# Low parts of the opening batch's two products ahead of the statistics of the next two batches, in an eight-core four-layer attention kernel

## The chip, the cores and the metric

The kernel runs on all eight cores of one Trainium2 chip, with the same program on every core and four of the 32 batches on each. The metric is the device time in microseconds of the slowest core. A core has five engines with a queue each: TensorE (PE; its weight loads are listed as PEld), VectorE (DVE), ScalarE (ACT), GpSimd (POOL) and SyncE (SP), which issues most of the DMAs.

## The reference

Four cross-attention layers run one after the other on `x` (32 batches, 128 x 512) with a context `ctx_2048` of the same shape. The first, layer 0, is where the change lies:

```
def _inorm(x):  # mean and variance over the 512 columns
    return (x - m) * rsqrt(v + EPS)
Mn = Wn @ _inorm(x_c) + bn
Mm = Wm @ _inorm(x_s) + bm
A  = softmax(Mn^T Mm, axis=-1)        # 512 x 512 for each batch
Ml = Wl @ x_s + bl
Mo = Ml A^T
x  = Wo @ Mo + bo + x_c
```

Here `x_c` is `x` and `x_s` the context. Layer 1 is grouped attention with a layer norm behind it, layer 2 attention over a normalised context with a gate, and layer 3 attention over context and `x` followed by an MLP of width 2048. Nothing in layers 1 to 3 is touched.

## The kernel before

The work is laid out in slots, one for each softmax tile of 128 queries. Layer 0 has 16 tiles on a core, four for each of its batches 0 to 3, in slots -16 to -1. The tables below count them from 0, so key -2 of the changed table is slot -18 and key -1 is slot -17, both ahead of the first tile. Layers 1 to 3 follow with 80 more tiles. Every engine walks over the same slots and issues, for each, what its own code says; an engine works through its queue in the order of issue. The loops are written out by hand, so the order in which one engine meets its waits is the order of the code and of the tables.

In layer 0 a batch goes this way. VectorE takes the statistics of the context rows (w = 0) and of the `x` rows (w = 1) in `column_variance`: a 512-wide BN_STATS, an aggregate and one or two small TENSOR_SCALARs. GpSimd raises the variance to the power -0.5 (`column_root`). VectorE (for batch 0) or ScalarE (`column_norm`, which the table calls "norm") normalises: on ScalarE that is a small ACTIVATE that makes the shift and a 512-wide one that makes `xn` or `cn`. TensorE makes the products Mm and Mn from `cn` and `xn`. ScalarE rounds each product into its high part (line 917) and VectorE takes what is left as the low part (line 1073, called `l_Mm_lo` and `l_Mn_lo` in the trace). The scores of a tile are three products (lines 779, 782 and 785): high by high, high by the low part of Mm, and the low part of Mn by high. VectorE takes the maxima of the scores (line 1058), ScalarE the exponentials with their sum (line 932), VectorE the reciprocal of the sum (line 1141), GpSimd the scaling (line 1293), and TensorE turns the tile (line 820) and weighs the values with it (line 830).

Within a slot VectorE issues, in this order: the maxima of the slot's tile, the reciprocal of the tile before it, a turned tile to be copied, the low parts of the products made in the slot, a weight to be rounded, and then what `L0_NORMS` lists for the slot. ScalarE issues a turned tile, the exponentials of the slot's tile, the high parts of the products, and then the norms that `L0_NORMS` lists. So on ScalarE both norms of batch 1 (key -1) stand ahead of the exponentials of the first tile. TensorE issues the scores of the slot's tile, then weighing, then turned tiles and new products. Products of batch 0 are made in slot -17; those of batch 1 in slot -14, behind the scores of the third tile.

Of the kernel before, what the change touches and what calls it, by code (L numbers as in the profile page):

```python
# [170 lines left out]
class Core:  # L171
# [55 lines left out]
    def plan_stream(self):  # L227
# [30 lines left out]
        for name in ("o3", "up0", "up1", "down0", "up2", "down1", "up3", "down2", "down3"):  # L258
# [4 lines left out]

L0_MASKS = (10, 19, 21)

L0_NORMS = {-2: [("stats", 1, 0), ("stats", 1, 1), ("stats", 2, 0)], -1: [("norm", 1, 1), ("stats", 2, 1), ("norm", 1, 0)],
            2: [("norm_by_dve", 2, 1), ("norm", 2, 0)], 4: [("stats", 3, 0)], 5: [("stats", 3, 1)], 6: [("norm", 3, 0)], 7: [("norm", 3, 1)]}


# [96 lines left out]
def at(session, slot):  # L366
    return (FIRST[session] if session >= 0 else -L0_TILES) + slot
# [119 lines left out]
def layers(core, out):  # L487
# [15 lines left out]
    for e, slots in NORMS.items():  # L503
        for slot, what in zip(slots, ("stats", 0, 1)):
            norms.setdefault(at(*slot), []).append((what, e))
    shifts = [(b, w) for slot in L0_NORMS.values() for what, b, w in slot if what == "norm"]
    out_slot = {job[1] * G + job[2]: s for s, at_slot in jobs.slots.items() for job in at_slot if job[0] == "o"}
    normed_units = [u for u in range(UNITS) if SESSIONS[u // G][0] != 2]

    with ExitStack() as stack:  # L510
# [393 lines left out]
        def _(act):  # L904
# [104 lines left out]
            for s in range(-L0_TILES - 2, SLOTS):  # L1009
# [10 lines left out]
                for job in jobs.slots.get(s, []):  # L1020
                    if job[0] != "t":
                        keep(job)
                for what, b, w in L0_NORMS.get(s + L0_TILES, []):
                    if what == "norm":
# [10 lines left out]
        def _(dve):  # L1035
# [192 lines left out]
            for s in range(-L0_TILES - 2, SLOTS):  # L1228
# [35 lines left out]

                for what, b, w in L0_NORMS.get(s + L0_TILES, []):
                    if what == "stats":
# [21 lines left out]
        def _(pool):  # L1288
            def normalise(t):
                H = heads(t)  # L1290
                pool.wait_ge(recip_done, nth(t))
                p = probs[:, t % RING, :].rearrange("p (h k) -> p h k", h=H)
                pool.tensor_tensor(p, p, recip[:, t % RING, 0:H].unsqueeze(2).to_broadcast([P, H, BANK // H]), ALU.mult).then_inc(scaled, 1)  # L1293
# [38 lines left out]
            for s in range(-L0_TILES - 2, SLOTS):  # L1332
                for t in tile_at(s, 1):
                    normalise(t)
                for what, b, w in L0_NORMS.get(s + L0_TILES, []):
                    if what == "stats":
# [81 lines left out]
```

## Time and profile before

| | |
|---|---|
| time before, median of 3 runs | 408.64 us (408.09 to 409.56) |
| time of the profiled execution | 408.58 us |
| span of its slowest core (core 2) | 406.7 us |
| spans of the eight cores | 401.5 to 406.7 us |
| busy, share of the span: PE, DVE, ACT, POOL | 94%, 65%, 56%, 59% |

The page and the rows are of the slowest core, core 2, unless another core is named; times are microseconds from the start of that core's span. The time of an execution lies 1.9 us above the span of its slowest core. Start times of consecutive rows can lie closer together than their durations, since an engine starts an instruction while the last results of the one before it are still being written.

### The profile page before, as it was taken

Reading aid. Unit: us, or ns where it says so; the run is one execution under the profiler, and the core shown is the slowest. Engines: PE = TensorE matmul, PEld = TensorE weight load, DVE = VectorE, ACT = ScalarE, POOL = GpSimd, SP = SyncE. Lnnn points to the kernel's source line nnn. Section 1 sums busy time; section 2 is a strip of 40 time slices with the busy share of each in tenths; the row PEclk is TensorE's granted clock in tenths of the full one; section 3 lists DMA queues with packets and bytes.
Section 4 is the critical chain, followed back from the end, with each engine's and each line's share of the span. In section 5 each row is a group of like instructions: output and inputs, shape, how many; then the busy total and the mean of one; then the engine's idle time right before and its main releaser. Section 6 shows DMA issues by size and latency. Waiting matters only on the chain.

```text
span 406.7 us, 9365 instructions; the slowest of 8 cores (401.5 to 406.7 us)
## 1 busy us (share of the span) xinstructions
PE 382.7 (94%) x3276; PEld 323.5 (80%) x3276; DVE 264.5 (65%) x1044; ACT 227.0 (56%) x758; POOL 238.4 (59%) x218
## 2 busy tenths in 40 slices
PE   5799999798999998989999999999999999999996
PEld 4456778587887797778898889887778998989885
DVE  3786655878899779747523756577695599591302
ACT  2669537889896867577616566659375341111100
POOL 3457873859875455887703643987887555852000
PEclk9899999899999999999999999999999999999999
DMA  7501737113311000242310100311302033330002
GB/s 208 187 2 52 193 106 157 52 54 106 110 50 53 2 2 2 103 184 105 116 40 2 54 0 2 106 56 52 131 2 83 24 105 103 105 104 2 0 2 103
DMA packets 9518, 29.65 MB, mean 73 GB/s; under 512 B 1152, under 2 KB 1280, under 8 KB 9472
## 3 DMA queue, kind: packets, MB, share of 16 engines
q1 hardware_dynamic: 9328, 29.04, 22.2%
q8 instruction: 27, 0.44, 0.4%
q14 instruction: 19, 0.16, 0.1%
q10 hardware_dynamic: 144, 0.02, 0.0%
HBM read 28.00 MB, written 1.05 MB: 71 GB/s over the span
## 4 chain that ended last, share of the span: by engine, by line
PE 73%; POOL 9%; DVE 7%; issue 6%; ACT 3%; DMA 1%; DVEq 0%; ACTq 0%; POOLq 0%
PE t_mm L72 14%; PE t_mm L74 14%; PE t_mm L73 13%; PE t_mm L820 8%; PE t_sc L810 3%; POOL w_lo L165 3%; POOL t_probs L1293 3%; PE t_sc L72 3%; PE t_sc L74 3%; PE t_sc L73 3%; PE t_o L864 2%; PE t_o L830 2%; DMA stage<-in_ctxT 1%; POOL cT_lo L165 1%; ACT t_probs L990 1%
## 5 line engine op out<-in xcount | busy, mean ns | idle before, releaser
L1293 POOL TENSOR_TENSOR t_probs<-t_probs,t_recip 128x512 f32<-128x512 f32 x96 | 102.3, 1072 | 70.9 <-DVE t_recip L1141 70.7
L990 ACT ACTIVATE t_probs<-t_masked,t_neg_max 128x128 f32<-128x128 f32 (+1 forms) x256 | 106.2, 419 | 19.0 <-DVE t_neg_max L1134 18.9
L165 POOL TENSOR_TENSOR w_lo<-stage,w_hi 128x512 fp32r<-128x512 f32 (+1 forms) x75 | 99.7, 1349 | 25.5 <-DVE w_hi L158 19.1
L1134 DVE CUSTOM_DVE_ANT_0 t_masked<-t_sc,mask 128x128 f32<-128x128 f32 (+1 forms) x256 | 67.2, 318 | 3.2 <-issue 3.1
L820 PE MATMUL t_mm<-identity,t_probs 128*128 128x128 f32 x384 | 57.8, 279 | 6.3 <-POOL t_probs L1293 6.1
L820 PEld LDWEIGHTS t_mm<-identity,t_probs 128*128 128x128 f32 x384 | 43.1, 141 | 19.6 <-POOL t_probs L1293 9.1
L974 ACT ACTIVATE t_probsT<-t_mm 128x512 f32<-128x512 f32 x52 | 30.7, 590 | 32.7 <-PE t_mm L820 31.8
L990 ACT ACTIVATION_READ_ACCUMULATOR t_probs<-t_masked,t_neg_max 128x1 f32 x256 | 48.9, 191 | 0.0
L72 PE MATMUL t_mm<-xT_hi,w_hi 128*128 128x256 f32 x160 | 46.9, 293 | 0.8 <-DVE xT_lo L1087 0.7
L74 PE MATMUL t_mm<-xT_hi,w_lo 128*128 128x256 f32 x160 | 45.1, 282 | 0.0
L73 PE MATMUL t_mm<-xT_lo,w_hi 128*128 128x256 f32 x160 | 45.1, 282 | 0.0
L1148 DVE COPY t_probsT<-t_mm 128x512 f32<-128x512 f32 x44 | 29.4, 671 | 7.8 <-PE t_mm L820 7.6
L72 PEld LDWEIGHTS t_mm<-xT_hi,w_hi 128*128 128x128 f32 x160 | 30.6, 191 | 1.9 <-DVE xT_lo L1087 1.1
L158 DVE CAST w_hi<-stage 128x512 fp32r<-128x512 f32 (+1 forms) x39 | 28.6, 783 | 4.8 <-DMA stage<-in_weights 4.8
L73 PEld LDWEIGHTS t_mm<-xT_lo,w_hi 128*128 128x128 f32 x160 | 30.6, 192 | 0.1
L74 PEld LDWEIGHTS t_mm<-xT_hi,w_lo 128*128 128x128 f32 x160 | 30.6, 191 | 0.0
L446 ACT ACTIVATE t_h<-t_sc,cols 128x256 f32<-128x256 f32 (+1 forms) x16 | 9.2, 573 | 33.0 <-PE t_sc L74 27.3
L72 PE MATMUL t_mm<-cT_hi,w_hi 128*128 128x256 f32 x72 | 21.4, 298 | 1.4 <-POOL cT_lo L165 1.0
L1141 DVE RECIPROCAL t_recip<-t_total 128x4 f32<-128x4 f32 (+2 forms) x96 | 15.8, 165 | 8.1 <-ACT t_probs L990 7.7
L1134 DVE DVE_READ_ACCUMULATOR2_ANT t_neg_max<- 128x1 f32 x256 | 21.0, 82 | 0.0
L156 ACT ACTIVATE w_hi<-stage 128x512 fp32r<-128x512 f32 x36 | 20.4, 624 | 0.9 <-DMA stage<-in_weights 0.9
L73 PE MATMUL t_mm<-cT_lo,w_hi 128*128 128x256 f32 x72 | 20.4, 283 | 0.0
(188 smaller groups left out, 945.0 us busy)
## 6 DMA issues: line engine op xcount, KB each, us to landing
stage<-in_weights SPq DMA_DIRECT2D x37, 512.0 KB, 3.3
stage<-in_ctxT SPq DMA_DIRECT2D x4, 512.0 KB, 4.7
l_c_sb<-in_ctx SPq DMA_DIRECT2D x4, 256.0 KB, 5.7
x_cur<-in_x SPq DMA_DIRECT2D x4, 256.0 KB, 6.4
t_r<-in_ctx SPq DMA_DIRECT2D x2, 512.0 KB, 6.8
out<-t_probsT SPq DMA_DIRECT2D x4, 256.0 KB, 2.0
t_rows<-in_rows SPq DMA_DIRECT2D x1, 896.0 KB, 8.9
t_rows<-in_rows SPq DMA_DIRECT2D x1, 768.0 KB, 7.9
```

Source lines behind the costliest of these rows:

```text
L72: pe.matmul(out, w_hi, m_hi, start=first, stop=False)
L73: pe.matmul(out, w_hi, m_lo, start=False, stop=False)
L74: return pe.matmul(out, w_lo, m_hi, start=False, stop=last)
L156: engine.activation(hi, source(self.stage(n)), ACT.Copy).then_inc(self.hi_done[1], 1)
L158: engine.tensor_copy(hi, source(self.stage(n))).then_inc(self.hi_done[0], 1)
L165: pool.tensor_tensor(lo, source(self.stage(n)), as_f32(hi), ALU.subtract).then_inc(self.lo_done, 1)
L820: last = pe.transpose(mm[k][:, n * P:(n + 1) * P], probs[:, t % RING, n * P:(n + 1) * P], identity[:, :])
L974: act.activation(probsT[:, t % TURNED, :], mm[k][:, :], ACT.Copy).then_inc(mm_kept[k], 1)
L990: last = act.activation(probs[:, t % RING, cols], masked[:, t % RING, cols], ACT.Exp, scale=-1.0, bias=neg_max[:, t % RING, n:n + 1], accu ...
L1134: last = dve.tensor_tensor_reduce(out=masked[:, t % RING, cols], in0=sc[t % TOGETHER][:, cols], in1=mask, scale=-1.0, scalar=-MASKED, op0= ...
L1148: dve.tensor_copy(probsT[:, t % TURNED, :], mm[k][:, :]).then_inc(mm_kept[k], 1)
L1293: pool.tensor_tensor(p, p, recip[:, t % RING, 0:H].unsqueeze(2).to_broadcast([P, H, BANK // H]), ALU.mult).then_inc(scaled, 1)
```

## The change

One table is rewritten. `L0_NORMS` says in which slot of layer 0 the statistics ("stats", batch, w) and norms are issued. The statistics of batch 1 move from key -2 to key -1, ahead of the two norms of batch 1, which stay. The statistics of batch 2 move from keys -2 and -1 to keys 0 and 1. All the rest of the table stays as it is.

```diff
-L0_NORMS = {-2: [("stats", 1, 0), ("stats", 1, 1), ("stats", 2, 0)], -1: [("norm", 1, 1), ("stats", 2, 1), ("norm", 1, 0)],
+L0_NORMS = {-1: [("stats", 1, 0), ("stats", 1, 1), ("norm", 1, 1), ("norm", 1, 0)], 0: [("stats", 2, 0)], 1: [("stats", 2, 1)],
             2: [("norm_by_dve", 2, 1), ("norm", 2, 0)], 4: [("stats", 3, 0)], 5: [("stats", 3, 1)], 6: [("norm", 3, 0)], 7: [("norm", 3, 1)]}
```

On VectorE, at the beginning of layer 0, this is the place behind the norm of batch 0's `x` rows (rows marked + are new there, names as in the trace, `l_c_sb` being the context rows):

```order
 L1048 TENSOR_SCALAR l_veps<-l_mv 128x1
 L1053 TENSOR_SCALAR l_xn<-x_cur,l_mv,l_rstd 128x512
+L1073 SCALAR_TENSOR_TENSOR l_Mm_lo<-t_mm,cols,l_Mm_hi 128x512
+L1073 SCALAR_TENSOR_TENSOR l_Mn_lo<-t_mm,cols,l_Mn_hi 128x512
 L1040 MEMSET l_carrier 128x1
 L1041 BN_STATS l_stats<-l_c_sb 128x6
```

The two low parts of batch 0 now stand ahead of three blocks of statistics that they stood behind.

Further on in VectorE's queue, around the statistics of batch 2 (the first two rows end its context statistics, the last two begin the statistics of its `x` rows):

```order
 L1047 TENSOR_SCALAR l_neg_mean<-l_mv 128x1
 L1048 TENSOR_SCALAR l_veps<-l_mv 128x1
-L1073 SCALAR_TENSOR_TENSOR l_Mm_lo<-t_mm,cols,l_Mm_hi 128x512
-L1073 SCALAR_TENSOR_TENSOR l_Mn_lo<-t_mm,cols,l_Mn_hi 128x512
+L1058 TENSOR_REDUCE t_neg_max<-t_sc 128x1
+L1141 RECIPROCAL t_recip<-t_total 128x1
 L1040 MEMSET l_carrier 128x1
 L1041 BN_STATS l_stats<-x_cur 128x6
```

The statistics of batch 2's `x` rows now stand behind the maxima of the second tile and the reciprocal of the first; the maxima of the first tile have moved ahead of batch 2's context statistics in the same way. From the maxima of the third tile on, VectorE's queue is the same as before.

On GpSimd the roots follow the statistics; `l_rstd` is the root and `t_probs` a tile being scaled:

```order
-L1319 TENSOR_TENSOR l_rstd<-l_veps,half 128x1 x6
-L1293 TENSOR_TENSOR t_probs<-t_probs,t_recip 128x512 x4
+L1319 TENSOR_TENSOR l_rstd<-l_veps,half 128x1 x5
+L1293 TENSOR_TENSOR t_probs<-t_probs,t_recip 128x512
+L1319 TENSOR_TENSOR l_rstd<-l_veps,half 128x1
+L1293 TENSOR_TENSOR t_probs<-t_probs,t_recip 128x512 x3
```

The root for batch 2's `x` rows moves behind the scaling of the first tile. The queues of TensorE, ScalarE and SyncE are the same before and after.

## Rows read from the trace of the kernel before

**Rows 1.** Spans and mean granted TensorE clock of three cores

```profile
core 0: 403.5 us, clock 0.995
...
core 2: 406.7 us, clock 0.991
...
core 5: 401.5 us, clock 0.999
```

**Rows 2.** The page: busy us, share of the span, instructions

```profile
PE 382.7 (94%) x3276; PEld 323.5 (80%) x3276; DVE 264.5 (65%) x1044; ACT 227.0 (56%) x758; POOL 238.4 (59%) x218
```

**Rows 3.** DVE timeline: start, duration, operation, [idle before, releaser]

```profile
8.81 0.55 DVE L1053 TENSOR_SCALAR l_xn<-x_cur,l_mv,l_rstd 128x512 f32<-128x512 f32 x1 [0.67 <-POOL l_rstd L1319]
9.29 0.69 DVE L1041 BATCH_NORM_STATS2 l_stats<-l_c_sb 128x6 f32<-128x512 f32 x1
...
10.37 0.69 DVE L1041 BATCH_NORM_STATS2 l_stats<-x_cur 128x6 f32<-128x512 f32 x1
...
12.52 0.74 DVE L1073 SCALAR_TENSOR_TENSOR l_Mm_lo<-t_mm,cols,l_Mm_hi 128x512 fp32r<-128x512 f32 x1
13.18 0.74 DVE L1073 SCALAR_TENSOR_TENSOR l_Mn_lo<-t_mm,cols,l_Mn_hi 128x512 fp32r<-128x512 f32 x1
...
16.70 0.15 DVE L1141 RECIPROCAL t_recip<-t_total 128x1 f32<-128x1 f32 x1
17.37 0.69 DVE L1058 TENSOR_REDUCE t_neg_max<-t_sc 128x1 f32<-128x512 f32 x1 [0.52 <-PE t_sc L785]
...
21.58 0.69 DVE L1058 TENSOR_REDUCE t_neg_max<-t_sc 128x1 f32<-128x512 f32 x1
```

**Rows 4.** ACT timeline of the same stretch

```profile
8.51 0.69 ACT L917 ACTIVATE l_Mm_hi<-t_mm,cols 128x512 fp32r<-128x512 f32 x1 [0.60 <-PE t_mm L711]
10.58 0.69 ACT L917 ACTIVATE l_Mn_hi<-t_mm,cols 128x512 fp32r<-128x512 f32 x1 [1.38 <-PE t_mm L711]
12.18 0.29 ACT L923 ACTIVATE l_shift<-l_neg_mean,l_rstd 128x1 f32<-128x1 f32 x1 [0.92 <-POOL l_rstd L1319]
12.51 0.81 ACT L925 ACTIVATE l_xn<-x_cur,l_shift,l_rstd 128x512 f32<-128x512 f32 x1
13.23 0.28 ACT L923 ACTIVATE l_shift<-l_neg_mean,l_rstd 128x1 f32<-128x1 f32 x1
13.54 0.81 ACT L925 ACTIVATE l_cn<-l_c_sb,l_shift,l_rstd 128x512 f32<-128x512 f32 x1
15.64 0.69 ACT L932 ACTIVATE t_probs<-t_sc,t_neg_max 128x512 f32<-128x512 f32 x1 [1.28 <-DVE t_neg_max L1058]
16.22 0.19 ACT L932 ACTIVATION_READ_ACCUMULATOR t_probs<-t_sc,t_neg_max 128x1 f32 x1
```

**Rows 5.** POOL timeline: the root for batch 1's x rows

```profile
11.60 0.55 POOL L1319 TENSOR_TENSOR l_rstd<-l_veps,half 128x1 f32<-128x1 f32 x1 [0.53 <-DVE l_veps L1048]
```

**Rows 6.** PE timeline: scores of the first tile, first turned tile

```profile
11.32 0.49 PE L779 MATMUL t_sc<-l_Mm_hi,l_Mn_hi 128*128 128x512 f32 x1 [0.78 <-ACT l_Mn_hi L917]
...
13.98 0.80 PE L785 MATMUL t_sc<-l_Mm_hi,l_Mn_lo 128*128 128x512 f32 x1 [0.16 <-DVE l_Mn_lo L1073]
...
20.57 0.60 PE L820 MATMUL t_mm<-identity,t_probs 128*128 128x128 f32 x4
```

**Rows 7.** Busy time by stretch; the number behind POOL's is the granted clock

```profile
14.00:15.00 1.00, 1.00 (x2) 0.81 (x3) 0.92 (x6) 0.35 (x1) 0.00 (x0) 0.50 0.86 331
79.00:80.00 1.00, 1.00 (x7) 1.00 (x6) 0.94 (x8) 1.00 (x5) 1.00 (x2) 0.50 1.00 369
```

**Rows 8.** DVE timeline of core 5: a low part, the fourth tile's maxima

```profile
11.82 0.74 DVE L1073 SCALAR_TENSOR_TENSOR l_Mm_lo<-t_mm,cols,l_Mm_hi 128x512 fp32r<-128x512 f32 x1
...
20.02 0.69 DVE L1058 TENSOR_REDUCE t_neg_max<-t_sc 128x1 f32<-128x512 f32 x1
```

**Rows 9.** PE timeline of core 5: the first scores of layer 1

```profile
59.64 1.17 PE L810 MATMUL t_sc<-k,q 32*128 32x128 f32 x32 [0.61 <-issue]
```

**Rows 10.** PE timeline of core 2: the same scores

```profile
61.17 1.17 PE L810 MATMUL t_sc<-k,q 32*128 32x128 f32 x32 [0.61 <-issue]
```

## The prediction, made before the changed kernel ran

> **What bounds the kernel now.** The spans come first [rows 1]: core 2 sets the time with 406.7 us, so the sum is made on it; its execution took 408.58 us, 0.06 under the median of 408.64, so 1.88 us lie outside the span and the two agree. The page's busy shares come next [rows 2]: TensorE is busy 94% of the span. That is an average, and the change moves work only between 9 and 18 us, so the timelines of that stretch decide.
>
> There VectorE runs without a break from 8.81 to the low parts at 12.52 and 13.18 [rows 3]. TensorE began the first tile's scores at 11.32 and issued the third product of them at 13.98, as soon as the low part of Mn was there [rows 6]. So the wait the change aims at is real. The high parts, from which the low parts are made, ended at 8.51 + 0.69 = 9.20 and 10.58 + 0.69 = 11.27 [rows 4]. VectorE could have made the low parts then, but was at the statistics of batches 1 and 2.
>
> The second thing to see is what these statistics feed. The root for batch 1's x rows ran on GpSimd at 11.60 [rows 5], ScalarE's shift followed at 12.18, and both norms of batch 1 were issued by 13.54 [rows 4]. They were done before ScalarE wanted the first tile's exponentials at 15.64, where it had been idle for 1.28 us. Since the norms stand ahead of these exponentials in ScalarE's queue, that idle time is the cover that they have now.
>
> **The change, part by part.** Nothing is added or removed. Each engine does the same instructions; only places change.
>
> *The low parts move up.* Mm_lo starts when `l_xn` lets go, at 9.29 instead of 12.52. Mn_lo cannot start before its high part at 11.27, so it starts at 11.31 (0.04 us for the hand-over, estimated; TensorE's in [rows 6], 11.32, is 0.05). VectorE stands idle from about 9.95 to 11.31. This is the new wait: behind Mn_lo in the queue are the statistics of batch 1, which took those 1.4 us before. Mn_lo lasts 0.66 from start to start (12.52 to 13.18 [rows 3]), so they begin at 11.97.
>
> *The statistics of batch 1 come later.* A block takes 1.08 (9.29 to 10.37 [rows 3]). The block of the x rows starts at 11.97 + 1.08 = 13.05; it started at 10.37, so it is 2.68 late. The root follows its start by 11.60 - 10.37 = 1.23 [rows 3, 5], at 14.28. ScalarE's shift follows the root by 12.18 - 11.60 = 0.58, at 14.86; the second norm follows the shift by 13.54 - 12.18 = 1.36, at 16.22; ScalarE is free 0.72 later (12.51 to 13.23), at 16.94 [rows 4, 5].
>
> *The first exponentials wait behind the norms.* They start at 16.94, where they started at 15.64. The first tile's scores are no longer what they wait for: the third product can go at about 12.1 instead of 13.98 [rows 6], and the maxima, behind both blocks, start at 13.05 + 1.08 = 14.13 and end near 14.8. So the exponentials are 1.30 late though the scores are 1.9 early.
>
> *The reciprocal holds the last moved block.* In VectorE's queue now come the context statistics of batch 2 and the second tile's maxima, done near 16.5, and then the reciprocal of the first tile. It waits for the first exponentials' sum, which ends 16.22 + 0.19 - 15.64 = 0.77 after their start [rows 4], at 17.71. Before, the reciprocal at 16.70 had no wait of its own [rows 3]. Behind it stand the statistics of batch 2's x rows: reciprocal at 17.75, statistics at 17.83 (0.08 between starts, half of the reciprocal's 0.15, estimated), third tile's maxima at 17.83 + 1.08 = 18.91. They started at 17.37 [rows 3]. **The term of the sum is 18.91 - 17.37 = +1.54 us.**
>
> *From there on* all queues are as before. TensorE isn't the late one: the products of batch 1 wait for the norms (about 16.0 and 17.0) and their high parts stand on ScalarE behind the third exponentials, which follow the maxima. So the low parts of batch 1, the first turned tile (20.57 [rows 6], which needs the bank of one of them) and the fourth tile's maxima (21.58 [rows 3]) come about 1.5 later, the latter at 23.1. GpSimd's moved root is due for a norm 3 us later and costs nothing; without that cover it would be its 0.55. No DMA is moved in a queue; all first loads are issued as before.
>
> *Does the delay reach the end?* The cores show it. Core 5 started the fourth tile's maxima at 20.02 and layer 1's scores at 59.64; core 2 at 21.58 and 61.17 [rows 3, 8 to 10]. 1.56 us of difference there are 1.53 us forty microseconds later, so nothing in layer 0 takes a delay up. I take all of it to the end: 408.58 + 1.54 = 410.1; **I forecast 410.2**, with 0.1 for what the clock may add (below).
>
> A rule of the Trainium skill (Perfetto Trace Analysis, Identifying Performance Opportunities) speaks against this forecast. It says to find the gaps on the most-contended engine and to make what they wait for start sooner. TensorE's is the highest busy share here, and the change shortens just such a gap. By that rule the kernel gains what the second rival gives; by the rows of the other queues it loses 1.54.
>
> **The granted clock.** It was 0.50, the 1.2 GHz level, from 14.0 us on, behind TensorE's gaps around the first scores, and again around 79 us [rows 6, 7]. Core 5, whose mean clock is 0.999, went from Mm_lo to the fourth tile's maxima in 8.20 us, core 2 in 9.06 [rows 3, 8]: the first fall cost 0.86. Now the first scores run closer together, but TensorE then waits for batch 1's norms (some 2 us) and, behind its early fourth scores, for the first turned tile (some 2 us). A fall behind the first of these is covered, as VectorE and ScalarE are late anyway. A fall behind the second would meet scores that matter. It is bounded by 0 and 0.86; I take 0.1. The fall at 79 us is the larger one: core 2's span is 406.7, core 0's 403.5 [rows 1], and from layer 1's first scores core 2 needed 345.5 us, core 5 341.9 [rows 1, 9, 10]. If no core has it in most executions after the change, up to 3.2 us go; if it hits a later core, a few tenths come.
>
> **The rivals.**
> 1. *The delay as worked out*, 410.2, own range 409.6 to 411.0: chance 0.58.
> 2. *TensorE was the bound of the stretch*, and the third product at 12.1 instead of 13.98 carries through: 408.58 - 1.87 = 406.7. For it speaks TensorE's 94% and its run without a gap from 13.98. It decides if the exponentials don't wait for the norms; but ScalarE's queue puts the norms first. Chance 0.07.
> 3. *The delay is there, and something later takes it up or the fall at 79 us goes away*: 407.6 to 409.7, middle 408.8. Against the first speak the two cores' rows up to 61 us; nothing shown rules out the second. Chance 0.22.
> 4. *The delay plus a fall of the clock on the fourth to sixth scores*: 410.1 + 0.86 = 411.0, up to 411.9 with a later stage hit too. Chance 0.10.
> 5. Anything else with a gain, 0.03.
>
> **How the numbers follow.** About 0.3%, 1.2 us, is what a measurement of this kernel can tell from no change: below 407.4 is faster, above 409.9 slower. Slower gets rival 4 and most of case 1 (0.10 + 0.52), which lies close to the line: 0.62. Same gets the rest of case 1 and nearly all of case 3: 0.06 + 0.21 = 0.27. Faster: 0.07 + 0.03 + 0.01 = 0.11. The range 407.7 to 411.9 leaves out the second rival and the end of the third.
>
> **What would show it.** In the profile after, on any core, counted from `l_xn` of batch 0 (8.81): Mm_lo at once, Mn_lo 2.5 later behind an idle VectorE; ScalarE's shift for batch 1 6.0 later; the first exponentials 8.1 later with no wait for the maxima; a reciprocal with about 1.3 us of wait on ScalarE; the fourth tile's maxima 14.3 later instead of 12.8; layer 1's first scores near 62.7. The forecast is wrong if the exponentials start near 14, if the statistics run during the wait for Mn's high part, or if layer 1 starts later by 1.5 and the span doesn't grow.

## The result, and the profile after

The changed kernel takes 411.06 us (median of 8 runs, 410.14 to 413.54) where the kernel before, on the same chip, takes 408.17 (407.92 to 409.62). The ratio is 1.0075, with a 95% interval of 1.0054 to 1.0096: slower, by 2.9 us in the medians. The forecast was 410.2, +1.6 us. So the sign was right, the time lies in the range of 407.7 to 411.9, and nearly half of the amount is still to be explained. Two executions further below, one of the kernel before (434.48 us) and one of the kernel that fills both waits with the early load (448.03 us), fell into a slower state at a lower clock on half of the chip and are left out of ratios and means.

The profiled execution took 412.1 us; its slowest core is core 4.

```profile
core 2: 409.3 us, clock 0.992
core 3: 406.9 us, clock 0.992
core 4: 409.7 us, clock 0.992
```

VectorE's timeline on core 4, which answers to [rows 3]; columns as there:

```profile
9.17 0.55 DVE L1053 TENSOR_SCALAR l_xn<-x_cur,l_mv,l_rstd 128x512 f32<-128x512 f32 x1 [0.67 <-POOL l_rstd L1319]
9.75 0.75 DVE L1073 SCALAR_TENSOR_TENSOR l_Mm_lo<-t_mm,cols,l_Mm_hi 128x512 fp32r<-128x512 f32 x1
11.65 0.75 DVE L1073 SCALAR_TENSOR_TENSOR l_Mn_lo<-t_mm,cols,l_Mn_hi 128x512 fp32r<-128x512 f32 x1 [1.15 <-ACT l_Mn_hi L917]
12.33 0.69 DVE L1041 BATCH_NORM_STATS2 l_stats<-l_c_sb 128x6 f32<-128x512 f32 x1
...
13.41 0.69 DVE L1041 BATCH_NORM_STATS2 l_stats<-x_cur 128x6 f32<-128x512 f32 x1
...
18.10 0.16 DVE L1141 RECIPROCAL t_recip<-t_total 128x1 f32<-128x1 f32 x1 [1.25 <-ACT t_probs L932]
18.19 0.69 DVE L1041 BATCH_NORM_STATS2 l_stats<-x_cur 128x6 f32<-128x512 f32 x1
...
19.26 0.68 DVE L1058 TENSOR_REDUCE t_neg_max<-t_sc 128x1 f32<-128x512 f32 x1
...
23.46 0.69 DVE L1058 TENSOR_REDUCE t_neg_max<-t_sc 128x1 f32<-128x512 f32 x1
```

Counted from `l_xn`, which began at 9.17 here and at 8.81 before, Mn_lo begins at 2.48. The two new waits are in brackets: 1.15 us for Mn's high part and 1.25 for the first exponentials. The third tile's maxima begin at 10.09 (before 8.56) and the fourth tile's at 14.29 (before 12.77), so 1.53 and 1.52 later than on core 2 before.

Core 2 before had a fallen clock in this stretch [rows 7], as had seven of the eight cores, and its third maxima waited 0.52 us for TensorE [rows 3]. On core 5, whose clock did not fall, they followed the reciprocal at once, 7.72 after `l_xn`, and the fourth came at 11.91:

```profile
15.83 0.67 DVE L1058 TENSOR_REDUCE t_neg_max<-t_sc 128x1 f32<-128x512 f32 x1
```

After the change core 4's clock did not fall in layer 0 at all, and on the other cores it fell only behind the new gaps. So at full clock the new order costs 14.29 - 11.91 = 2.38 us; on core 2 before, the fall had taken 0.86 of that already, and 1.52 is what is left.

ScalarE on core 4, for [rows 4]:

```profile
15.23 0.29 ACT L923 ACTIVATE l_shift<-l_neg_mean,l_rstd 128x1 f32<-128x1 f32 x1 [3.61 <-POOL l_rstd L1319]
...
16.59 0.81 ACT L925 ACTIVATE l_cn<-l_c_sb,l_shift,l_rstd 128x512 f32<-128x512 f32 x1
17.30 0.67 ACT L932 ACTIVATE t_probs<-t_sc,t_neg_max 128x512 f32<-128x512 f32 x1
```

ScalarE now waits 3.61 us for batch 1's root instead of 0.92, and the first exponentials follow the second norm without a bracket: it is the norm, not the maxima, that they wait for. They begin 8.13 after `l_xn`, where [rows 3, 4] give 6.83.

TensorE on core 4, for [rows 6]:

```profile
12.46 0.50 PE L785 MATMUL t_sc<-l_Mm_hi,l_Mn_lo 128*128 128x512 f32 x1
...
16.42 1.12 PE L711 MATMUL t_mm<-l_xn,l_weights 128*128 128x512 f32 x2 [2.08 <-ACT l_xn L925]
...
22.26 0.63 PE L820 MATMUL t_mm<-identity,t_probs 128*128 128x128 f32 x4 [2.09 <-DVE l_Mn_lo L1073]
```

The first scores' last product is 1.88 earlier counted from `l_xn`. Two gaps stand behind it that core 2 did not have before, 2.08 us for the norm and 2.09 for a low part of batch 1.

Most of the rest of the loss lies 50 us later. The first two rows below are of the kernel before on core 2, the others of the changed kernel on core 4: VectorE's context statistics for layer 2, and TensorE's transposition behind them.

```profile
71.36 0.69 DVE L1207 BATCH_NORM_STATS2 t_c_stats<-t_r 128x6 f32<-128x512 f32 x1 [2.40 <-issue]
76.60 0.66 PE L752 MATMUL t_mm<-identity,x_cur 128*128 128x128 f32 x4 [2.00 <-DVE x_cur L1063]
```

```profile
73.50 0.69 DVE L1207 BATCH_NORM_STATS2 t_c_stats<-t_r 128x6 f32<-128x512 f32 x1 [2.68 <-issue]
78.75 0.66 PE L752 MATMUL t_mm<-identity,x_cur 128*128 128x128 f32 x4 [2.29 <-DVE x_cur L1063]
```

```profile
80.00:81.00 1.00, 0.23 (x1) 0.23 (x2) 0.93 (x5) 1.00 (x4) 1.00 (x2) 0.50 0.00 0
82.00:84.00 2.00, 2.00 (x11) 2.00 (x11) 1.28 (x11) 2.00 (x10) 2.00 (x2) 0.50 0.46 180
84.00:86.00 2.00, 2.00 (x12) 2.00 (x11) 0.00 (x0) 1.48 (x7) 1.21 (x2) 0.50 0.17 25
```

The wait marked "issue" is one for a DMA, the load of layer 2's first context, which SyncE issued at 62.20 on core 2 before and at 64.06 on core 4 after. It was put down to no engine, and it shows only as idle time. On core 2 before the load landed 9.1 us after its issue and on core 4 after 9.4, which is when the statistics began. Behind TensorE's gap the granted clock was 0.50, the 1.2 GHz level (the last three rows, of core 4). That was so on six cores, and on cores 2 and 4 it stayed there about twice as long as on the others; before it was so on two cores, 1 and 2, for the shorter time. Layer 1's first scores began at 63.04 on core 4, from where it took 346.7 us. The cores without a fall there took 341.9 and 342.7.

A third place tells cores apart and is easily taken for the second. At about 180 us TensorE waits on some cores for GpSimd's low part of a context; on core 2 before:

```profile
182.16 0.38 PE L72 MATMUL t_mm<-cT_hi,w_hi 128*128 128x256 f32 x1 [1.03 <-POOL cT_lo L165]
```

Compared with core 5 before, core 2 lost 2.57 us between layer 1's first scores and ScalarE's copy of a turned tile at 93.95 (89.85 on core 5), and 1.2 more around this row.

### The profile page after: what moved, and what is told of

The parts are those of the page before. It is cut to its first block, busy times and chain, and to the rows that moved or that the text cites. A ratio compares the mean times of both kernels' runs of the same rounds, so it can differ in the third digit from the quotient of the medians.

```text
span 409.7 us, 9365 instructions; the slowest of 8 cores (404.2 to 409.7 us)
## 1 busy us (share of the span) xinstructions
PE 383.2 (94%) x3276; PEld 323.6 (79%) x3276; DVE 264.0 (64%) x1044; ACT 226.7 (55%) x758; POOL 238.5 (58%) x218
## 4 chain that ended last, share of the span: by engine, by line
PE 72%; POOL 9%; DVE 7%; issue 7%; ACT 4%; DMA 1%; DVEq 0%; POOLq 0%; ACTq 0%
PE t_mm L72 14%; PE t_mm L74 13%; PE t_mm L73 13%; PE t_mm L820 8%; PE t_sc L810 3%; POOL w_lo L165 3%; POOL t_probs L1293 3%; PE t_sc L72 3%; PE t_sc L74 3%; PE t_sc L73 3%; PE t_o L864 2%; PE t_o L830 2%; DVE t_masked L1134 1%; POOL cT_lo L165 1%; PE t_mm L752 1%
```

## The experiments

The experiments were measured in two groups of four kernels, each with its own runs of the kernel before beside it (408.17 in the first, 408.22 in the second). One execution of each kernel was profiled, so what is said of single cores is of that one. "Early stage" is the distance from the start of `l_xn` to the first weighing of the values (PE, `t_o`), in the profiled execution; it is 17.3 to 18.2 before (17.33 on core 5, whose clock had not fallen, 17.95 to 18.18 on the others) and 19.70 to 20.13 after. "Core mean" is the mean span over all eight cores of all executions compared: 404.07 before, 406.65 after.

### Batch 1's statistics ahead again

```diff
-L0_NORMS = {-1: [("stats", 1, 0), ("stats", 1, 1), ("norm", 1, 1), ("norm", 1, 0)], 0: [("stats", 2, 0)], 1: [("stats", 2, 1)],
+L0_NORMS = {-2: [("stats", 1, 0), ("stats", 1, 1)], -1: [("norm", 1, 1), ("norm", 1, 0)], 0: [("stats", 2, 0)], 1: [("stats", 2, 1)],
```

> The statistics of batch 1 stand ahead of batch 0's low parts again, as before the change; only the two blocks of batch 2 stay behind the first and the second tile's maxima. Theory (the delay comes from batch 1's statistics standing behind the wait for Mn's high part): counted from the start of batch 0's l_xn on VectorE, the low parts are at 2.64 and 3.30, the first exponentials at 5.45 (before 6.83, changed 8.13), the third tile's maxima at 8.07 (before 8.56, changed 10.10), and the first weighing (PE, t_o) 17.7 to 18.2 (before 18.2, changed 19.7); about 0.5 us faster than before, 1.5 to 3 us faster than the changed kernel. Rival (any earlier low part lets the clock or TensorE's order cost time): first weighing at 19 or later, no gain against before.

Measured: 408.74 us, ratio to before 1.0004 (0.9986 to 1.0022). First exponentials at 5.45 to 5.47, third maxima at 8.05 to 8.07, early stage 17.67 to 17.69 on all cores. The places forecast for VectorE and ScalarE were hit to 0.02 us, and the changed kernel's loss is gone (2.3 us). The gain of 0.5 against before isn't in the time, though; core mean 404.15. Against core 5 before the early stage is 0.35 longer. On this execution's slowest core, core 6:

```profile
71.00 0.69 DVE L1207 BATCH_NORM_STATS2 t_c_stats<-t_r 128x6 f32<-128x512 f32 x1 [2.72 <-issue]
```

Here what the early stage gave was met by a longer wait for the context, and the clock fell behind it for the longer time. That this is why the gain is missing in the other executions too was not tested with this kernel. The row led to the experiments with the early load below.

### Batch 2's two blocks together

```diff
-..., 0: [("stats", 2, 0)], 1: [("stats", 2, 1)],
+..., 0: [("stats", 2, 0), ("stats", 2, 1)],
```

> The changed kernel with both blocks of batch 2's statistics behind the first tile's maxima, so that none stands behind the reciprocal that waits for the first exponentials. Theory: the exponentials stay at 8.13 from l_xn, the reciprocal still waits, but the third tile's maxima follow it at once: 9.02 instead of 10.10; first weighing 18.6 instead of 19.7; 1.1 us faster than the changed kernel, 0.5 slower than before. Rival (the last block hides in a wait and only the late exponentials count): first weighing unchanged at 19.7 and the time of the changed kernel.

Measured: 409.59 us, ratio 1.0032 (1.0012 to 1.0052). Third maxima at 9.01 to 9.08, early stage 18.61 to 18.72: both 1.1 shorter than changed, as the theory says. The time is 1.5 below the changed kernel's where 1.1 was expected, and 1.4 above before where 0.5 was. On core 3 the maxima follow the reciprocal at once:

```profile
17.49 0.16 DVE L1141 RECIPROCAL t_recip<-t_total 128x1 f32<-128x1 f32 x1 [0.18 <-ACT t_probs L932]
17.57 0.67 DVE L1058 TENSOR_REDUCE t_neg_max<-t_sc 128x1 f32<-128x512 f32 x1
```

### One block in the wait

```diff
-L0_NORMS = {-1: [("stats", 1, 0), ("stats", 1, 1), ("norm", 1, 1), ("norm", 1, 0)], 0: ...
+L0_NORMS = {-2: [("stats", 1, 0)], -1: [("stats", 1, 1), ("norm", 1, 1), ("norm", 1, 0)], 0: ...
```

> The changed kernel with batch 1's context statistics moved back ahead of the low parts, into the time in which VectorE waits for Mn's high part. Theory: Mm_lo at 1.56 and Mn_lo at 2.50 from l_xn, the same as in the changed kernel for Mn_lo; batch 1's x statistics 1.08 earlier, so norms and first exponentials 1.08 earlier (7.05), third tile's maxima at 9.02, first weighing at 18.6: 1.1 us faster than the changed kernel. Rival (the low part of Mn being early is what costs, by the clock): unchanged.

Measured: 410.06 us, ratio 1.0055 (1.0034 to 1.0077). First exponentials at 7.05 to 7.18, third maxima at 9.01 to 9.13, early stage 18.62 to 18.76 on six cores. The block cost nothing in the wait, here on core 4:

```profile
9.39 0.69 DVE L1041 BATCH_NORM_STATS2 l_stats<-l_c_sb 128x6 f32<-128x512 f32 x1
10.46 0.74 DVE L1073 SCALAR_TENSOR_TENSOR l_Mm_lo<-t_mm,cols,l_Mm_hi 128x512 fp32r<-128x512 f32 x1
11.40 0.75 DVE L1073 SCALAR_TENSOR_TENSOR l_Mn_lo<-t_mm,cols,l_Mn_hi 128x512 fp32r<-128x512 f32 x1 [0.20 <-ACT l_Mn_hi L917]
```

On cores 1 and 4 the early stage was 19.07 and 19.05; there the clock had fallen behind the second gap. So the early stage is 1.1 shorter as expected, while the median is only 1.0 below the changed kernel's, and 1.9 above before where the stage gives 0.5. The late context load (wait of 1.03 to 2.67 on every core) is the suspect again; this kernel was not run with the early load.

### Both waits filled

Batch 1's statistics ahead of the low parts, and batch 2's x statistics where VectorE waits for the high part of batch 1's Mn. The table alone can't put them there, since what it lists comes behind the low parts of a slot, so a call is added to VectorE's loop, and the table's entry for it is passed over there:

```diff
+L0_NORMS = {-2: [("stats", 1, 0), ("stats", 1, 1)], -1: [("norm", 1, 1), ("norm", 1, 0)], 0: [("stats", 2, 0)],
+            2: [("stats", 2, 1), ("norm_by_dve", 2, 1), ("norm", 2, 0)],
...
                 for t in tile_at(s, 1):
                     invert(t)
+                if s + L0_TILES == 2:
+                    column_variance(2, 1)
...
-                    if what == "stats":
+                    if what == "stats" and (b, w) != (2, 1):
                         column_variance(b, w)
```

> Batch 1's statistics ahead of the low parts as before, batch 2's context statistics behind the first tile's maxima, and batch 2's x statistics behind the second reciprocal, where VectorE before the change stood idle 1.35 us for the high part of batch 1's Mn. Theory: first exponentials at 5.45 from l_xn, third tile's maxima at 7.0 to 7.4, first weighing 16.7 to 17.1 (before 18.2): 1.1 to 1.5 us faster than before. Rival (TensorE is the bound there once its clock has fallen): low parts of batch 1 not before 10.3 from l_xn, first weighing 17.8 or later, gain under 0.4 us.

Measured: 406.53 us, ratio 0.9962 (0.9948 to 0.9976): faster than before by 1.6 us. Third maxima at 6.97 to 6.99, early stage 16.58 to 16.61, a little below the range. On core 5 the block and the low part behind it:

```profile
16.87 0.69 DVE L1041 BATCH_NORM_STATS2 l_stats<-x_cur 128x6 f32<-128x512 f32 x1
...
18.03 0.75 DVE L1073 SCALAR_TENSOR_TENSOR l_Mn_lo<-t_mm,cols,l_Mn_hi 128x512 fp32r<-128x512 f32 x1
```

Mn_lo begins 9.09 after `l_xn`, where it was 10.68 before (19.49 on core 2, with an idle VectorE for 1.35 us ahead of it).

The gain of the early stage has two parts. Against core 5 before, at full clock, the early stage is 0.7 shorter (17.33 to 16.60). The other 0.9 of core 2's 1.6 is the fall at 14 us, which seven of eight cores had before and none has here. The rival's condition, a fallen clock, is therefore not met by this kernel's profile; it is met on cores 0 and 7 of the same kernel with the early load, below: there batch 1's low part is at 9.09 and 9.21 and the first weighing at 16.97 and 16.94. So the rival is out, and the fall costs some 0.35 us of the stage.

This kernel also shows what a fall near 77 us costs by itself. Cores 6 and 1 waited almost the same time for the context (first and third row), and TensorE's gaps behind it were 2.07 and 0.93 us on core 6, 2.10 and 0.92 on core 1. Core 1's clock fell, core 6's did not:

```profile
69.33 0.69 DVE L1207 BATCH_NORM_STATS2 t_c_stats<-t_r 128x6 f32<-128x512 f32 x1 [2.46 <-issue]
90.38 0.58 ACT L974 ACTIVATE t_probsT<-t_mm 128x512 f32<-128x512 f32 x1
```

```profile
69.78 0.69 DVE L1207 BATCH_NORM_STATS2 t_c_stats<-t_r 128x6 f32<-128x512 f32 x1 [2.49 <-issue]
92.23 0.58 ACT L974 ACTIVATE t_probsT<-t_mm 128x512 f32<-128x512 f32 x1
```

The copy of the turned tile begins 31.29 us after layer 1's first scores on core 6 (59.09) and 32.72 after them on core 1 (59.51). The fall cost 1.4 us. On core 5 before, which had neither wait nor fall, it is 30.21, so the wait alone cost 1.1.

### The context load earlier, in three kernels

SyncE issues layer 2's first context and rows behind the first half of `o1` instead of behind three more loads. The second group puts this into the kernel before, the changed kernel and the one that fills both waits:

```diff
-            for name in order[4:8]:
-                stream.load(sp, name)
+            stream.load(sp, order[4])
             sp.wait_ge(mm_done, jobs.done(("Mm", -1, B - 1)))
             sp.dma_start(rows2..., a["rows2"]...).then_inc(rows2_loaded, 16)
             sp.dma_start(c_norm, both(2)).then_inc(c_loaded, 16)
+            for name in order[5:8]:
+                stream.load(sp, name)
```

> The kernel before with the load of layer 2's first context and its two rows issued two weight loads and one context load earlier on SyncE, at about 43.6 us instead of 61.7. Theory (the spread between cores behind 68 us comes from VectorE's wait for this load, which opens a gap on TensorE behind which the clock falls): the wait of 1.2 to 2.4 us ahead of the context statistics is gone on every core, TensorE's gap behind it is 1.0 on all, the clock no longer falls near 79 us, and from layer 1's first scores to the end every core takes 341.8 to 342.6 (now up to 345.5); about 2.5 us faster than before. Rival (the load's time only moves the traffic, or the fall has its own cause): the falls stay and the gain is under 0.5 us.

> The changed kernel with the same earlier load. Theory (the change costs 1.54 at the beginning, and what it costs beyond that is this wait and the clock behind it): slowest core near 63.1 + 342 = 405, the kernel 4 us faster than the changed one and about 1.5 slower than the kernel before with the earlier load. Rival (the rest of the change's cost has another cause): more than 2.2 us slower than the kernel before with the earlier load.

> The kernel that fills both waits of VectorE, with the earlier load. Theory: first weighing 16.6 from l_xn as without it, no wait for the context, slowest core 402 to 402.6, so 404.0 to 404.5 us: about 4 us faster than before and 1.5 faster than the kernel before with the earlier load. Rival (the two gains overlap): no better than either alone.

| kernel | us | ratio to before (95%) | core mean |
|---|---|---|---|
| before, load early | 407.11 | 0.9972 (0.9950 to 0.9994) | 403.63 |
| changed, load early | 408.77 | 1.0016 (0.9999 to 1.0034) | 405.24 |
| both waits filled, load early | 405.37 | 0.9923 (0.9905 to 0.9942) | 402.16 |

In all three the wait for the context is gone on all 24 profiled cores, TensorE's gap behind it is 1.0, and no core's clock fell between 70 and 90 us. Rows of the changed kernel with the early load, core 0:

```profile
70.23 0.69 DVE L1208 BATCH_NORM_STATS2 t_c_stats<-t_r 128x6 f32<-128x512 f32 x1
```

```profile
76.95 0.66 PE L753 MATMUL t_mm<-identity,x_cur 128*128 128x128 f32 x4 [1.01 <-DVE x_cur L1064]
```

With the load early the change costs 408.77 - 407.11 = 1.66 us in the medians and 405.24 - 403.63 = 1.61 in the core means, against the 1.54 of the sum. With the late load it costs 2.89 and 2.58. This is the experiment that divides the loss: some 1.6 from the order at the beginning, some 1.0 to 1.2 from what the delay meets at the context load. Resampling the executions puts the second part at 0.5 to 1.5 us in the core means, so it is there, but its size is rough. The changed kernel with the early load was expected 4 us below the changed one, near 405 on its slowest core; it came 2.3 below, with 407.0 on core 0, which lost 1.8 us around 182 us, behind a wait of 1.58 for GpSimd's `cT_lo`. The third kernel is the best of the study, 2.85 us faster than before; its two gains add up (1.1 and 1.6), though 404.0 to 404.5 was expected.

The gain of the early load alone was put too high, 1.1 us instead of 2.5 (0.4 in the core mean). One reason is a fall in a stage that wasn't looked at. In the kernel before with the early load, cores 5 and 7, the slowest with 406.4 us, had one at 182 us, behind a gap of 2.27 us:

```profile
180.53 0.38 PE L72 MATMUL t_mm<-cT_hi,w_hi 128*128 128x256 f32 x1 [2.27 <-POOL cT_lo L165]
```

```profile
182.00:183.00 1.00, 1.00 (x14) 0.77 (x17) 0.48 (x1) 0.00 (x0) 1.00 (x2) 0.50 1.01 389
184.00:185.00 1.00, 1.00 (x24) 0.72 (x24) 0.64 (x8) 0.00 (x0) 0.00 (x0) 0.50 0.13 25
```

### The changed kernel with TensorE's gap filled

```diff
+                if job == ("x", 1, 1):
+                    at_least(pe, mm_kept[jobs.bank(job)], jobs.before(job))
+                    for _ in range(6):
+                        pe.matmul(to[:, 0:P], identity[:, :], identity[:, :], start=True, stop=True)
                 if kind == "x" and e >= G:
                     wait_result(pe, e - G, job[2])
```

> The changed kernel with six products of the identity with itself put ahead of the transposition of batch x(1,1), into TensorE's gap of 1.0 to 2.6 us; they are extra work whose result is overwritten. The context load stays late. Theory (the clock's fall, and not only the wait, is what the late load costs): the gap splits, no core's clock falls near 80 us, and from layer 1's first scores to the end the cores take 341.9 to 343.8 (343.6 with a wait of 2.2 and no fall), slowest core 406 to 407: about 2 us faster than the changed kernel. Rival (the wait itself is the cost and the fall a symptom without price): cores with the wait still take 344.3 to 346.7 and nothing is gained.

Measured: 410.08 us, ratio 1.0031 (1.0011 to 1.0051); core mean 405.94, which is 0.71 below the changed kernel's. Each core shows the six products as one row (x12, 1.50 us). On core 1 the wait for the context was 2.44 us, near that of core 4 after the change (2.68), and the clock stayed up:

```profile
76.07 1.50 PE L737 MATMUL t_mm<-identity 128*128 128x128 f32 x12
78.28 0.66 PE L756 MATMUL t_mm<-identity,x_cur 128*128 128x128 f32 x4 [0.71 <-DVE x_cur L1067]
```

```profile
81.00:82.00 1.00, 1.00 (x11) 1.00 (x10) 0.94 (x8) 1.00 (x6) 1.00 (x2) 1.00 0.84 324
```

Core 1 took 343.1 us from layer 1's first scores on; core 4 of the changed kernel, with 2.68 of wait and the fall, took 346.7. No core's clock fell near 80 us; core 6, the slowest with 408.9, had a fall of the later kind near 185. Core 4 had the longer kind of fall; the closer pair is core 6 after the change, with 2.40 of wait and the short kind, which took 345.6, of which 1.3 was lost around 180 us. To the copy of the turned tile, core 1 here took 31.3 us (94.11), core 6 after 32.6 (95.06). So the fall is a cost of its own, as the two cores above show too, and the rival is out. But the gain was 1.0 us where 2 were expected.

## Why the prediction was right, and where it fell short

- **The low parts move up, the statistics later.** Right. Mn_lo began 2.48 after `l_xn` (2.50 worked out), the first exponentials 8.13 (8.13), the third maxima 10.09 (10.10), the fourth 14.29 (14.3). The two new waits stood where they were placed. Only Mm_lo did not start "at once": it came 0.57 to 1.47 after `l_xn`, behind its own high part, which cost nothing since Mn_lo came later anyway.
- **What causes the 1.54.** Right for core 2, and shown piece by piece. A block of 1.08 us moved out of the path at either of two places (both of batch 2 ahead, one of batch 1 in the wait) takes 1.1 off the early stage. Batch 1's statistics put back take off all of it. The term has a part that the sum does not name: it is the cost of the order at full clock, 2.38, less the 0.86 of the first fall, which the change takes off the maxima's path. The prediction priced that fall, and its sum holds it by being made on core 2, without naming it.
- **"TensorE was the bound of the stretch"**, the second rival. It fell. That gap was indeed shortened, by 1.88 us, and the kernel got slower. The rows show why: the next thing TensorE waited for was the norm, with 2.08 us, which the same edit had made late. The Trainium skill (Perfetto Trace Analysis, Identifying Performance Opportunities) advises to find the gaps of the most-contended engine and to make what they wait for start sooner; here that gave the wrong sign.
- **"I take all of it to the end."** Right up to layer 1's first scores: 62.27 to 63.14 on the eight cores (62.7 forecast for core 2; it was 62.85). The mean of the eight cores moved by 1.8 (60.81 to 62.63), more than core 2's term, since the core without a fall before had more to lose. The experiments with the early load give 1.6 at the end.
- **The granted clock.** Here a term was off. The prediction sized a fall behind the second gap by 0.86 and took 0.1. It came on cores 3, 5 and 6, whose early stage is 20.11 to 20.13 instead of 19.70: 0.41 each. That is not what was missed: cores 2 and 4, the slowest, had no such fall. So it is chance that the time lies at the 411.0 of the fourth rival, a fall on the fourth to sixth scores.
- **The fall at 79 us was taken as luck.** This is the step that failed. The prediction kept core 2's 345.5 us from layer 1 to the end, and allowed only a few tenths more, or up to 3.2 less if the fall went away. It did not go away: six cores had it after, two before. The slowest cores took 346.4 and 346.7 after. The prediction read the clock's fall and not the wait ahead of it, which VectorE's timeline showed before already (2.40 us on core 2), marked as issue. It also put all of what core 2 needed over core 5, 345.5 less 341.9, down to the fall: by the two cores with both waits filled, some 1.1 of it was the wait itself and some 1.4 the fall (an estimate from them), and 1.2 the place at 182 us. After the change core 4 took 34.18 us from layer 1's first scores to the copy of the turned tile (97.22), where core 2 before took 32.78: that is 1.4 us more for the same stage. With the wait taken away by an earlier load, the change costs close to what the sum said (1.6).
- **"No DMA is moved in a queue."** True, but the load is issued behind work that the change delays, and on which cores and for how long it is waited for changes with it: 0 to 2.40 us before, 0 to 3.04 after, 0.22 to 2.72 with batch 1's statistics put back, 1.01 to 2.60 with both waits filled. Why it lands later after its issue in most variants isn't shown. It may be that loads of several cores meet, now that the cores run closer together (layer 1's scores spread over 0.9 us after, 1.6 before); no run tests that.

## What to carry to other kernels

In a queue that runs in order, an instruction moved ahead of others carries its own wait with it, and everything behind it starts after that wait: before moving it, ask what it waits for and how late the things behind it may be. Work that is ready belongs into the wait itself; the same statistics that cost 1.5 us behind the wait gained 1.6 us when both of VectorE's waits were filled with them (in core 2's early stage, 0.7 by the order and 0.9 by a clock that no longer fell). And idle time that no engine releases can be a wait for a DMA: if a later load is issued from a delayed point, its wait has to be in the sum. Before a difference between two cores is put down to one event, it has to be followed stage by stage.

## What the runs showed of the hardware

- Near 77 us the granted clock fell behind gaps of TensorE of about 2 us, on most cores that had them but not on all. In most of these cases a second gap of 0.9 stood close behind (2.29 and 0.93 on core 4 after the change). It isn't needed: on core 5 of the kernel that fills both waits the clock fell at about 75.9, behind a gap of 2.02 us and ahead of the second, which ended at 77.17. Two cores of that kernel with the same gaps did differently, 2.10 and 0.92 with a fall, 2.07 and 0.93 without. It never fell there behind gaps of 1.01 and 0.63, on the 24 cores with the early load, nor on the eight cores with extra products in the gap (1.50 us of work).
- A fall in the early stage cost 0 to 0.85 us, by what stood behind it: 0.62 to 0.85 on seven cores before, 0.41 on cores 3, 5 and 6 after, nothing on core 1 after (19.71) and on cores 3 and 7 with batch 1's statistics put back (17.68 and 17.69). The short kind near 77 us cost 1.4 between two cores with the same wait (both waits filled), and 1.2 between cores 5 and 2 with one block in the wait (32.15 and 30.98 us to the copy of the turned tile, waits of 2.09 and 2.14).
- The difference between the cores of one execution came mainly from four things: where layer 0 ended (layer 1's first scores at 59.64 to 61.20 before), the wait for one load, the falls, and the wait for GpSimd at about 180 us. The eight spans were 401.5 to 406.7 us before and 404.2 to 409.7 after, with the same program on each.
